# A new order of ScalarE's casts, copies and statistics in a Winograd convolution with group normalization

### What does this kernel compute?

```python
def _gn(v, G=32, eps=1e-5):
    B_, C_, H_, W_ = v.shape
    g = v.reshape(B_, G, C_ // G, H_, W_)
    m = jnp.mean(g, axis=(2, 3, 4), keepdims=True)
    s = jnp.var(g, axis=(2, 3, 4), keepdims=True)
    return ((g - m) / jnp.sqrt(s + eps)).reshape(v.shape)

x = x + _L0_conv_ref(_gn(x), L0_conv_weight, L0_conv_bias)   # 3x3, padding 1
```

### What was edited?

ScalarE's program is written out step by step. The cast of A now stands before the copy of R in stage 0 of every step. The cast of B stands two copies earlier in steps 0 and 2 (ahead of the copy of Y in stage 1) and stays where it was in steps 1 and 3. The cast of R for step 2 (`high_rest(2, second)`) moves from the start of step 1 to the end of step 0, ahead of the last copy. The sum over A comes ahead of the copy of Y in stage 2 of step 0 instead of behind it; that over B at the very start of step 1, ahead of its first copy; that over R behind the last copy of stage 0, and `split_means` behind the copy of Y in stage 1; in step 2 the squares of R stand ahead of R's copy in stage 0, `centre` and `split_spreads` move to stage 1, and `deviation` to behind the copy of Y. TensorE's second average follows the products of Y. VectorE's four `inverse` steps are interleaved with the four instructions of `rows`. SyncE stores A and B and loads their late rows before it stores R.

```diff
--- before.py
+++ after.py
@@ -315,14 +315,15 @@
                             if not (first and (par, j) == (0, 0)):
                                 sp.wait_ge(products, STEP_PRODUCTS * k)
                             stack((j + 1) % STEPS, (j + 1) % 2)
-                        if not (first and (par, j) == (0, 0)):
-                            for t in (A, B, R):
-                                sp.wait_ge(finished[t // 2], k)
-                                store(image - (2 if j == 0 else 0), par if j else 1 - par, t, (j - 1) % STEPS)
-                        if j == 0 and not final:
-                            for t in (A, B, R):
-                                sp.wait_ge(y_stored[1 - par][t], STEPS * UNIT_INC[t] * (m + par) + CREDIT)
-                                load(image + 2, 1 - par, t, LATE)
+                        for units in ((A, B), (R,)):
+                            if not (first and (par, j) == (0, 0)):
+                                for t in units:
+                                    sp.wait_ge(finished[t // 2], k)
+                                    store(image - (2 if j == 0 else 0), par if j else 1 - par, t, (j - 1) % STEPS)
+                            if j == 0 and not final:
+                                for t in units:
+                                    sp.wait_ge(y_stored[1 - par][t], STEPS * UNIT_INC[t] * (m + par) + CREDIT)
+                                    load(image + 2, 1 - par, t, LATE)
 
             for m in range(PAIRS // 2):
                 body(m, first=m == 0, last=m == PAIRS // 2 - 1)
@@ -428,10 +429,10 @@
                             paired(stage, AB_X, j, slice(0, 2), stage == 0).then_inc(products, 1)
                         if (j, stage) == (2, 0) and not last:
                             average(n + 1, 0)
+                        pe.wait_ge(copied[AB_Y], STAGES * k + stage + 1)
+                        paired(stage, AB_Y, j, slice(0, 2), stage == 0).then_inc(products, 1)
                         if (j, stage) == (2, 2) and not last:
                             average(n + 1, 1)
-                        pe.wait_ge(copied[AB_Y], STAGES * k + stage + 1)
-                        paired(stage, AB_Y, j, slice(0, 2), stage == 0).then_inc(products, 1)
                         pe.wait_ge(copied[R], STAGES * k + stage + 1)
                         single(stage, j).then_inc(products, 1)
 
@@ -558,46 +559,92 @@
                     p, p_par = 2 * m + par + 1, 1 - par
                     for j in range(STEPS):
                         k = 8 * m + 4 * par + j
-                        ahead = not (final and j == STEPS - 1)
-                        jn, par_n = (j + 1) % STEPS, (par + (j + 1) // STEPS) % 2
-                        stats = j if not final else None
-                        if ahead:
-                            if jn == 0:
+                        stats = not final
+                        following = (par + (j + 1) // STEPS) % 2, (j + 1) % STEPS
+                        second = (par + (j + 2) // STEPS) % 2, (j + 2) % STEPS
+
+                        def high_rest(ahead, where):
+
+                            to = k + ahead - 1
+                            for i in (0, 1):
+                                act.wait_ge(stacked[to % 2][i], STACK_INC * (to // 2 + 1))
+                            high(k + ahead, R, *where)
+
+                        if j == 0:
+                            high_rest(1, following)
+                            copy_stage(0, k, AB_X, j)
+                            copy_stage(0, k, AB_Y, j)
+                            high(k + 1, A, *following)
+                            copy_stage(0, k, R, j)
+                            copy_stage(1, k, AB_X, j)
+                            high(k + 1, B, *following)
+                            copy_stage(1, k, AB_Y, j)
+                            copy_stage(1, k, R, j)
+                            copy_stage(2, k, AB_X, j)
+                            if stats:
+                                sum_x(p, p_par, A, m + par, 0)
+                            copy_stage(2, k, AB_Y, j)
+                            high_rest(2, second)
+                            copy_stage(2, k, R, j)
+                        if j == 1:
+                            if stats:
+                                sum_x(p, p_par, B, m + par, 2)
+                            copy_stage(0, k, AB_X, j)
+                            copy_stage(0, k, AB_Y, j)
+                            high(k + 1, A, *following)
+                            copy_stage(0, k, R, j)
+                            if stats:
+                                sum_x(p, p_par, R, m + par, 4)
+                            copy_stage(1, k, AB_X, j)
+                            copy_stage(1, k, AB_Y, j)
+                            if stats:
+                                split_means(p)
+                            copy_stage(1, k, R, j)
+                            high(k + 1, B, *following)
+                            copy_stage(2, k, AB_X, j)
+                            if stats:
+                                sum_squares(p, p_par, A, 7)
+                            copy_stage(2, k, AB_Y, j)
+                            copy_stage(2, k, R, j)
+                        if j == 2:
+                            high_rest(1, following)
+                            copy_stage(0, k, AB_X, j)
+                            if stats:
+                                sum_squares(p, p_par, B, 8)
+                            copy_stage(0, k, AB_Y, j)
+                            high(k + 1, A, *following)
+                            if stats:
+                                sum_squares(p, p_par, R, 9)
+                            copy_stage(0, k, R, j)
+                            copy_stage(1, k, AB_X, j)
+                            high(k + 1, B, *following)
+                            copy_stage(1, k, AB_Y, j)
+                            if stats:
+                                centre(p, p_par)
+                                split_spreads(p)
+                            copy_stage(1, k, R, j)
+                            copy_stage(2, k, AB_X, j)
+                            copy_stage(2, k, AB_Y, j)
+                            if stats:
+                                deviation(p)
+                            copy_stage(2, k, R, j)
+                        if j == 3:
+                            if not final:
                                 act.wait_ge(rstd_ready, p + 1)
-                            for i in (0, 1):
-                                act.wait_ge(stacked[j % 2][i], STACK_INC * (4 * m + 2 * par + j // 2 + 1))
-                            high(k + 1, R, par_n, jn)
-                        copy_stage(0, k, AB_X, j)
-                        if stats == 1:
-                            sum_x(p, p_par, B, m + par, 2)
-                        if stats == 2:
-                            sum_squares(p, p_par, B, 8)
-                        copy_stage(0, k, AB_Y, j)
-                        if stats == 2:
-                            centre(p, p_par)
-                        copy_stage(0, k, R, j)
-                        if ahead:
-                            high(k + 1, A, par_n, jn)
-                        if stats == 2:
-                            sum_squares(p, p_par, R, 9)
-                            split_spreads(p)
-                        copy_stage(1, k, AB_X, j)
-                        if stats == 1:
-                            sum_x(p, p_par, R, m + par, 4)
-                            split_means(p)
-                        copy_stage(1, k, AB_Y, j)
-                        copy_stage(1, k, R, j)
-                        if ahead:
-                            high(k + 1, B, par_n, jn)
-                        copy_stage(2, k, AB_X, j)
-                        if stats == 2:
-                            deviation(p)
-                        if stats == 1:
-                            sum_squares(p, p_par, A, 7)
-                        copy_stage(2, k, AB_Y, j)
-                        if stats == 0:
-                            sum_x(p, p_par, A, m + par, 0)
-                        copy_stage(2, k, R, j)
+                                high_rest(1, following)
+                            copy_stage(0, k, AB_X, j)
+                            copy_stage(0, k, AB_Y, j)
+                            if not final:
+                                high(k + 1, A, *following)
+                            copy_stage(0, k, R, j)
+                            copy_stage(1, k, AB_X, j)
+                            copy_stage(1, k, AB_Y, j)
+                            copy_stage(1, k, R, j)
+                            if not final:
+                                high(k + 1, B, *following)
+                            copy_stage(2, k, AB_X, j)
+                            copy_stage(2, k, AB_Y, j)
+                            copy_stage(2, k, R, j)
 
             for m in range(PAIRS // 2):
```

(15 more changed lines are left out.)

### Where does the old version spend its time?

One profiled execution on the slowest core, in us unless ns is written; L12 is line 12 of the kernel. 1 busy time (PEld: TensorE's weight loads), 2 busy tenths in 40 slices (PEclk: granted clock), 3 DMA queues, 4 the chain that ended last, 5 costly groups with the idle time before them and its releaser, 6 DMA issues.

```text
span 1494.3 us, 49748 instructions
## 1 busy us (share of the span) xinstructions
PE 1402.4 (94%) x21676; PEld 1155.8 (77%) x21676; DVE 1347.6 (90%) x2420; ACT 912.7 (61%) x1538; POOL 78.7 (5%) x133
## 2 busy tenths in 40 slices
PE   1499999999999999999999999999999999999997
PEld 0377878879787877878778787877878878787887
DVE  7989989999998988989999998988989999998995
ACT  6266573856648476673847658476674946657442
POOL 1010010101001010010101001010000101001000
PEclk9999999999999999999999999999999999999999
DMA  6454748557374654838557474745838456474533
GB/s 185 123 149 120 221 110 235 132 166 199 94 226 132 192 146 125 231 96 241 137 168 187 101 225 125 209 132 131 233 85 255 129 170 178 117 216 119 132 100 99
DMA packets 85084, 237.99 MB, mean 159 GB/s; under 512 B 14720, under 2 KB 14848, under 8 KB 78720
## 3 DMA queue, kind: packets, MB, share of 16 engines
q1 hardware_dynamic: 84864, 234.79, 56.2%
HBM read 79.17 MB, written 77.07 MB: 105 GB/s over the span
## 4 chain that ended last, share of the span: by engine, by line
PE 73%; ACT 10%; DVE 7%; DMA 4%; issue 3%; SPq 1%; POOL 0%; ACTq 0%; DVEq 0%; POOLq 0%
PE ps L371 50%; PE ps L388 23%; ACT unread L466 3%; DMA xt<-x 2%; ACT unread L450 2%; ACT va L519 2%; DMA out<-xt 2%; ACT prod L531 1%; DVE diff L671 1%; DVE va L706 1%; ACT split_spread L502 1%; DVE vr L706 1%; DVE v L695 1%; DVE xt L746 1%; ACT vr L519 1%
## 5 line engine op out<-in xcount | busy, mean ns | idle before, releaser
L371 PE MATMUL ps<-va,ua 128*64 128x454 f16 (+2 forms) x6930 | 660.8, 334 | 46.4 <-DVE va L706 15.8
L371 PEld LDWEIGHTS ps<-va,ua 128*64 128x64 f16 x6930 | 429.9, 110 | 182.6 <-issue 22.0
L388 PE MATMUL ps<-va,ua 128*64 128x227 f16 (+1 forms) x6912 | 366.0, 249 | 1.1 <-ACT prod_r L536 1.1
L531 ACT ACTIVATE prod<-ps,unscale 128x336 f32<-128x336 f32 (+1 forms) x384 | 219.4, 580 | 188.9 <-PE ps L371 186.5
L388 PEld LDWEIGHTS ps<-va,ua 128*64 128x64 f16 x6912 | 319.8, 110 | 19.0 <-ACT prod_r L536 1.8
L706 DVE SCALAR_TENSOR_TENSOR va<-v,rstd,va 128x1008 f16<-128x1008 f32 (+1 forms) x128 | 184.6, 1442 | 92.9 <-ACT va L519 92.9
L371 PE MATMUL ps<-st,ur 128*64 128x454 f16 (+2 forms) x2310 | 265.7, 332 | 0.0
L519 ACT ACTIVATE va<-v,rstd 128x1008 f16<-128x1008 f32 (+1 forms) x128 | 163.1, 1274 | 92.0 <-DVE v L699 90.1
L536 ACT ACTIVATE prod_r<-ps,unscale 128x448 f32<-128x448 f32 (+1 forms) x192 | 112.2, 584 | 170.2 <-PE ps L388 169.8
L671 DVE TENSOR_TENSOR diff<-xt 128x896 f32<-128x896 f32 (+1 forms) x192 | 185.8, 968 | 0.3
L371 PEld LDWEIGHTS ps<-st,ur 128*64 128x64 f16 x2310 | 147.7, 109 | 48.8
(11 more groups left out here) (88 smaller groups left out, 1256.6 us busy)
## 6 DMA issues: line engine op xcount, KB each, us to landing
xt<-x SPq DMA_DIRECT2D x32, 1232.0 KB, 9.0
st<-vr SPq DMA_DIRECT2D x192, 171.1 KB, 3.4
out<-xt SPq DMA_DIRECT2D x64, 448.0 KB, 5.0
st<-vr SPq DMA_DIRECT2D x192, 128.4 KB, 3.4
out<-xt SPq DMA_DIRECT2D x64, 336.0 KB, 4.4
xt<-x SPq DMA_DIRECT2D x32, 616.0 KB, 12.4
out<-xt SPq DMA_DIRECT2D x64, 224.0 KB, 2.9
st<-vr SPq DMA_DIRECT2D x64, 171.0 KB, 3.8
```

Of the source, the lines that this page charges most:

```text
L371: mm = nc.tensor.matmul(to(side), lhs[:, side * REST:(side + 1) * REST], rows_, start=(start and i == 0), stop=(i == TERMS - 1), skip_grou ...
L388: mm = nc.tensor.matmul(ps[i * REST:(i + 1) * REST, R_BANK + chain, 0:n * WP - 1], lhs[:, P:CH], rows_, start=(stage == 0 and i_term == 0) ...
L531: nc.scalar.mul(prod[:, stage, slot, 0:2 * n * W].rearrange("p (t c) -> p t c", c=W), ps[:, slot, 0:2 * n * WP].rearrange("p (t c) -> p t ...
```

### How long did it take before?

| | |
|---|---|
| time, median of 3 runs | 1498.19 us (1497.8 to 1503.15) |
| the profiled execution: its own time | 1496.06 us |
| its span in the trace | 1494.3 us |
| TensorE busy | 1402.4 us (94%) |
| VectorE busy | 1347.6 us (90%) |
| ScalarE busy | 912.7 us (61%) |
| mean granted TensorE clock | 0.999 |
| mean DMA rate | 159 GB/s |

### What was expected?

The prediction took TensorE to bound the kernel. From 1498 us it took off 20 us of waits given back and added 12 us of new waits around the start of step 1: 1490 us, range 1476 to 1506 us.

### What happened to the run time?

New time over old: 1.0145, so slower.

The changed kernel takes 1520.95 us (median of 4 runs, 1519.64 to 1523.38) against 1498.44 us before: a ratio of 1.0145, 95% interval 1.0121 to 1.0169. It is 22.5 us slower where 1490 us was forecast. The profiled execution took 1519.64 us, its span is 1517.9 us.

The account below looks back on a forecast made before the run.

Parts of the forecast that it names:

- TensorE bounds the kernel, and its short waits are what there is to win or lose: Whole kernel: TensorE busy 1402.4 of 1494.3 us; winnable waits are 15.4 us on ScalarE's copies and 15.0 us at step starts.
- The end of step 0 and the start of step 1: Sums, copies and R's cast crowd ahead of step 1's first copy; TensorE waits 0.8 us per pair, 12 us in all.
- The new order of SyncE: Load of A's late rows, which the sum over A awaits in step 0, comes an estimated 1 us earlier.
- Both waits of step 2: Step 2: TensorE's 0.82 us for a copy (12 us over 15 pairs) and VectorE's 2.65 us for B's cast nearly go.
- the 15 us at the starts of steps: Step starts, where VectorE's last low part comes late: most of TensorE's 15 us of wait goes with VectorE earlier.
- 20 us come back: Step 2 and the step starts: the nearly removed waits together give back about 20 us.
- The strongest way to the other side: End of step 0, start of step 1: load no earlier, new wait 2 us per pair, 30 us, time 1508 us.

### Why was the prediction wrong?

The main cause of the measured outcome: in step 0 the sum over A was put ahead of the copy of Y of stage 2. It waits there for the load of the late rows of A (2.92 us in a pair that was looked at), and VectorE's `rows`, which need that copy, wait with it: 68.9 us in 17 waits where it was 5.2 us in 2. With this one swap undone the changed kernel took 1488.88 us in place of 1520.95 us; made alone in the kernel before it raised the time from 1499.28 to 1524.67 us. With the sum over A left out and a sum of equal length over the weights in its place, which doesn't wait for the load, the changed kernel took 1467.18 us. So it is the load's arrival that is inherited, not the length of the sum. The chain of the changed kernel shows a loop that each pair pays for: the load releases the sum, the sum the copy, the copy VectorE, and VectorE's low part of R the stacking of R's parts, behind which SyncE issues the store that must land before the next load.

**TensorE bounds the kernel, and its short waits are what there is to win or lose: this step failed.** It holds for the kernel before, whose chain lies on TensorE for 73%. But VectorE was 90% busy too, with about 6 us of wait for casts per pair (92.9 us over 16 pairs), and it became the bound: 55% of the chain after the change against 7%, with TensorE's busy time the same within 3 us. The prediction weighed each moved sum by one consumer, the bank that TensorE wants back; it never asked when VectorE wants the copy. VectorE at 89% needed only a new wait of some 4 us per pair to become the limit. The Trainium skill, "Perfetto Trace Analysis", section "Identifying the Most-Contended Engine", has one improve the engine with the highest occupancy first, and has TensorE judged by MFU (the share of its peak arithmetic rate) and by the busy share of its weight loads, not by that of its matmuls. By the weight loads (77% before, 75% after) VectorE (90% and 89%) is the most contended engine in both kernels. The trace agrees after the change, where VectorE has most of the chain, and not before it, where TensorE has 73%.

**The end of step 0 and the start of step 1 cost TensorE 0.8 us per pair, 12 us in all: right place, but the price was too low and the wrong reader paid it.** Putting the copy of Y ahead of the sum over A again was worth 32 us, where this term had 12 us. The sums were seen to crowd there, and TensorE's waits for paired copies did grow, by 18.4 us. But they are a mark of that loop and not its cause. With the sum over B moved behind the first copy of step 1 the wait of 1.00 us at that copy vanished, 0.47 us of new wait and 0.36 us of longer wait stood later in the step, and the time was 1524.64 us, no less than before that edit. With the copy of Y alone put back, the same waits fell from 33.8 to 11.1 us. TensorE is not out of danger there for all that: with the sum over A ahead of the copy of Y as the only change to the kernel before, the chain went from that copy to TensorE in 10 pairs and to VectorE in 3, where in the changed kernel it went to VectorE in all 15.

**The new order of SyncE brings the load an estimated 1 us earlier: wrong.** In the pair that was looked at, step 0 began before the change at 597.99 us and the late rows of A released the sum at 620.80 us; after, 606.25 and 629.08 us. That is 22.8 us behind the start of the step both times. The stores of R, which the change moves behind the load, weren't what held it. Before, the load was issued 6.60 us behind the store of A (610.85 and 617.45 us); after, 6.49 us behind it (619.68 and 626.17 us), when that store had landed.

**Both waits of step 2 nearly go, most of the 15 us at the starts of steps too, and 20 us come back: in part right, and hidden under the loss.** VectorE's waits for A's and B's casts fell from 92.9 to 27.3 us, TensorE's wait of 0.82 us in step 2 is not in the pair that was looked at, and with the swap in step 0 undone the kernel is faster than before by 9.5 us (ratio 0.9932, 0.9907 to 0.9957). The waits at the starts of steps didn't go: 15.0 us before, 16.2 us after, and 9.1 us with that swap undone. What was missed in step 2 is a second new wait of VectorE: `centre` and `split_spreads` in stage 1 stand ahead of R's copy, and `halve` waits 39.4 us in 16 waits for it. With that copy moved ahead of them the changed kernel took 1509.39 us; with both edits it took 1480.8 us, which is 17.6 us less than the kernel before and near the 20 us of the forecast.

**The strongest way to the other side was named as a load that comes no earlier, 1508 us.** The load did come no earlier, and the 30 us named for that are close to the 32.1 us of the swap. That closeness is luck: the 30 us were 2 us per pair of TensorE waiting for a bank, and the loss came through VectorE. The rest of the distance from 1508 to 1520.95 us is in the 20 us set against it. With the swap undone only 9.5 us of them were there, and 17.6 us once R's copy was also moved ahead of `centre`.

What stays open: how the 53.8 us between the changed kernel and the one whose sum doesn't wait for the load divide within the pair. Putting the copy of Y ahead of the sum gives 32.1 us of it; R's cast, which stands behind the sum as well and for which VectorE then waited 36.6 us, is the likely rest: with the copy of Y put back, the chain ran from the load through the sum and R's cast to VectorE in 10 of the 13 pairs in which it passed the load at all. Moving that cast alone was not tried.

### What carries over to other kernels?

Before an instruction that waits for a load is moved ahead of a copy on an in-order engine, list every engine that reads the copy, not only the one that wants its buffer back, and compare the load's landing with the earliest of them. When two engines are each about 90% busy, a few microseconds of new wait per period can make the second one the limit, as some 4 us per pair did here. Read the chain for it: the busy times hardly changed here, and TensorE's waits looked like the cause. If the load in turn waits for a store of the same loop, each period pays for it again. The Trainium skill, "DMA: Bandwidth & Descriptors", section "Rules for kernel authors", advises to issue a DMA early and wait on its semaphore late. The runs here agree with the second half: waiting one copy later was worth 32 us.

### What did the runs show that was not expected?

The way of one load costs more than its own wait. ScalarE's waits for loads were 62.1 us in the changed kernel and 14.6 us in the one whose sum read other data, a difference of 47.5 us, and the time fell by 53.8 us, the whole of it and a little more; why more isn't shown. A wait of VectorE of 39 us for R's copy is in both kernels: removing it gained 11.6 us in the changed kernel, while the kernel without the wait for the load has it (39.3 us) and yet TensorE on 95% of its chain.
